# Wide second layer, outputs by halves and a rebuilt first stage in a routed mixture of experts

## What was changed

The second layer multiplies the high part of the hidden activations by the high and the low weights in one matmul of 512 columns (two pieces of 256 from places 4096 elements apart), the low part by the high weights in one of 256. Each half tile of 128 rows has its own bank of PSUM, sum, gate and output DMA. In the first stage ScalarE normalises pairs 1 to 7 in place of VectorE, routing stands behind the coefficients of the pair, the row buffer holds four pairs, the first pair is rotated with VectorE's multiply-add, and semaphores for small loads are separate. The first expert's load starts after pair 1 is rotated, its high half is copied in two pieces later, its low half is made by VectorE, and the second expert's load stands among the scatters. The first tile is loaded after four pairs, and its first layer stands ahead of the second tile's transposes. The diff, cut:

```diff
@@ -31,7 +31,8 @@
 MAXT = N * TOPK // ET + E - 1
 SURE = N * TOPK // ET
 
-EARLY = (2, 2, 1)
+EARLY = (4, 2, 1)
+RB = 4
...
-        rows = sb("rows", [P, GT, ROW])
+        rows = sb("rows", [P, RB * PT, ROW])
...
-        y_ps = [ps[:, 6, :], ps[:, 7, :]]
+        y_ps = [ps[:, 6 + r, :].rearrange("p (w d) -> p w d", d=D) for r in range(ETB)]
+        w_sides = wts[:].rearrange("p (s w e) -> p s w e", s=2, w=2)
...
+        def rows_of(g):
+
+            pairs = GROUPS[g]
+            return slice(pairs[0] % RB * PT, (pairs[-1] % RB + 1) * PT)
...
+        def first_before_next(s):
+
+            return isinstance(s, int) and s == 1
...
-                    (b2_all[:], exp_b2.rearrange("e d -> (e d)").partition_broadcast(P)),
...
-            sp.wait_ge(pad_ready, 2)
-            sp.dma_start(sent_tile(E * CAP), pad_rows[:]).then_inc(pads_fixed, 16)
-            sp.dma_start(out[N:N + ET, :].rearrange("(r p) d -> p r d", p=P), pad_rows[:, :, 0:D]).then_inc(pads_fixed, 16)
...
+                if n == 2:
+                    sp.wait_ge(pad_ready, 2)
+                    sp.dma_start(sent_tile(E * CAP), pad_rows[:]).then_inc(pads_fixed, 16)
+                    sp.dma_start(out[N:N + ET, :].rearrange("(r p) d -> p r d", p=P),
+                                 pad_rows[:, :, 0:D]).then_inc(pads_fixed, 16)
+                    sp.dma_start(b2_all[:], exp_b2.rearrange("e d -> (e d)").partition_broadcast(P)).then_inc(b2_in, 16)
...
+            load_early(4)
             load_early(2)
...
-            pool.wait_ge(x_in[1], 16)
+            pool.wait_ge(rotated, 2)
             load_expert(0)
...
-            pool.wait_ge(w_high, 1)
-            split_static(0)
-            pool.wait_ge(w_ready, 1)
-            load_expert(1)
...
             for g, pairs in enumerate(GROUPS):
                 pool.wait_ge(slots_ready, g + 1)
                 for n in pairs:
+                    if n == PAIRS - 3:
+                        pool.wait_ge(w_ready, 1)
+                        load_expert(1)
                     pool.wait_ge(rows_filled, n + 1)
-                    for i in range(n % 2 * PT, (n % 2 + 1) * PT):
+                    for i in range(n % RB * PT, (n % RB + 1) * PT):
                         for k in range(TOPK):
                             nc.gpsimd.indirect_dma_start(
                                 out=sent, out_offset=bass.IndirectOffsetOnAxis(ap=slot_u[:, k, i:i + 1], axis=0),
-                                in_=rows[:, i, :], in_offset=None).then_inc(rows_sent[n % 2], 16)
+                                in_=rows[:, i, :], in_offset=None).then_inc(rows_sent[n % RB], 16)
...
-                    pool.wait_ge(y_ready, t + 1 if isinstance(s, int) else outputs)
                     for r in range(ETB):
+                        pool.wait_ge(y_ready, t * ETB + r + 1 if isinstance(s, int) else outputs)
+                        if not isinstance(s, int):
+                            pool.reg_add(outputs, outputs, 1)
                         nc.gpsimd.indirect_dma_start(
                             out=out, out_offset=bass.IndirectOffsetOnAxis(ap=dest[:, i, r:r + 1], axis=0),
                             in_=y[:, i % 2, r, :], in_offset=None, compute_op=ALU.add).then_inc(added, 16)
...
                 for a in range(2):
-                    nc.scalar.mul(dst[:, :, a, :], src[:, :, a, :], cs[:, a, b:b + 1])
-                    last = nc.scalar.mul(side[:, :, a, :], src[:, :, a, :], sn[:, a, b:b + 1])
+                    last = nc.scalar.mul(dst[:, :, a, :], src[:, :, a, :], cs[:, a, b:b + 1])
+                    if n >= 1:
+                        last = nc.scalar.mul(side[:, :, a, :], src[:, :, a, :], sn[:, a, b:b + 1])
                 last.then_inc(scaled, 1)
+
+            def normalise(n):
+
+                act.wait_ge(shifts, n)
+                for i in range(PT):
+                    last = nc.scalar.activation(z[:, n % 2, i, :], xr[:, n % 3, i, :], ACT.Identity,
+                                                bias=shift[:, n % 2, i:i + 1], scale=rs[:, n % 2, 0, i:i + 1])
+                last.then_inc(normed, 1)
...
+            def high_half(e, h):
+
+                act.wait_ge(stage_in, 32 * (e + 1))
+                cols = slice(h * (WE // 2), (h + 1) * (WE // 2))
+                return nc.scalar.copy(wts[:, 2 * e * WE + cols.start:2 * e * WE + cols.stop], stage[:, cols])
...
-
-            act.wait_ge(stage_in, 32)
-            nc.scalar.copy(wts[:, 0:WE], stage[:]).then_inc(w_high, 1)
-            inverse_roots(1)
             products(2, 0)
             products(2, 1)
-
+            inverse_roots(1)
             act.wait_ge(soft_in, 1)
             nc.scalar.activation(soft[:, 1], soft[:, 0], ACT.Exp, scale=-1.0).then_inc(soft_ex, 1)
             act.wait_ge(soft_p1, 1)
             nc.scalar.activation(soft[:, 2], soft[:, 1], ACT.Ln).then_inc(soft_ln, 1)
+            normalise(1)
             apply_norm(0)
-            for n in range(2, PAIRS + 1):
+            for n in range(2, PAIRS):
                 if n + 1 < PAIRS:
                     products(n + 1, 0)
+                    products(n + 1, 1)
                 inverse_roots(n)
-                if n + 1 < PAIRS:
-                    products(n + 1, 1)
+                normalise(n)
+                apply_norm(n - 1)
+                fill_rows(n - 2)
                 if routed_at(n):
-                    fill_rows(n - 2)
                     gate_exp(routed_at(n) - 1)
-                    apply_norm(n - 1)
-                else:
-                    apply_norm(n - 1)
-                    if n == PAIRS:
-                        gate_exp(len(GROUPS) - 2)
-                    fill_rows(n - 2)
+                    if routed_at(n) == 1:
+                        high_half(0, 0)
+                    if routed_at(n) == 2:
+                        high_half(0, 1).then_inc(w_high, 1)
+            inverse_roots(PAIRS)
+            fill_rows(PAIRS - 2)
+            apply_norm(PAIRS - 1)
+            gate_exp(len(GROUPS) - 2)
             fill_rows(PAIRS - 1)
             gate_exp(len(GROUPS) - 1)
 
-            act.wait_ge(stage_in, 64)
-            nc.scalar.copy(wts[:, 2 * WE:3 * WE], stage[:]).then_inc(w_high, 1)
-
...
+                            if isinstance(t, int) and t == 0:
+                                high_half(1, 0)
+                                high_half(1, 1).then_inc(w_high, 1)
+
...
-                        act.wait_ge(y_biased, t + 1)
                         if later(s, 4):
                             act.wait_ge(added, (t - 1) * (16 * ETB))
                         for r in range(ETB):
-                            last = nc.scalar.mul(y[:, i % 2, r, :], y_raw[:, i % 2, r, :], gate[:, i, r:r + 1])
-                        last.then_inc(y_ready, 1)
+                            act.wait_ge(y_biased, t * ETB + (r + 1))
+                            nc.scalar.mul(y[:, i % 2, r, :], y_raw[:, i % 2, r, :],
+                                          gate[:, i, r:r + 1]).then_inc(y_ready, 1)
...
+            def rotate_first(j):
+
+                src, dst = (v[:, 2 * j:2 * j + 2, :].rearrange("p i (g a r) -> p (i g) a r", a=2, r=2)
+                            for v in (xin[:, 0], xr[:, 0]))
+                dve.wait_ge(scaled, j + 1)
+                for a in range(2):
+                    nc.vector.scalar_tensor_tensor(dst[:, :, a, 0], src[:, :, a, 1], sn[:, a, j:j + 1], dst[:, :, a, 0],
+                                                   ALU.mult, ALU.add)
+                    last = nc.vector.scalar_tensor_tensor(dst[:, :, a, 1], src[:, :, a, 0], minus_sn[:, a, j:j + 1],
+                                                          dst[:, :, a, 1], ALU.mult, ALU.add)
+                if j == 1:
+                    last.then_inc(rotated, 1)
+                    dve.wait_ge(rotated, 1)
...
+            def token_shift(n):
+                nc.vector.scalar_tensor_tensor(shift[:, n % 2, :], mv[:, :, 0], -1.0, rs[:, n % 2, 0, :], ALU.mult,
+                                               ALU.mult).then_inc(shifts, 1)
...
                 for n in pairs:
-                    if n >= 2:
-                        dve.wait_ge(rows_sent[n % 2], 16 * TOPK * PT * (n // 2))
-                nc.vector.tensor_copy(rows[:, tt, D + E], tok[:, tt])
+                    if n >= RB:
+                        dve.wait_ge(rows_sent[n % RB], 16 * TOPK * PT * (n // RB))
+                nc.vector.tensor_copy(rows[:, rr, D + E], tok[:, tt])
...
-            rotate(0)
+                nc.vector.tensor_copy(slot_u[:, :, rr], slot_f[:, :, tt]).then_inc(slots_ready, 1)
+
+            def low_halves(e):
+
+                for h in range(2):
+                    cols = slice(h * (WE // 2), (h + 1) * (WE // 2))
+                    hi = slice(2 * e * WE + cols.start, 2 * e * WE + cols.stop)
+                    lo = slice(hi.start + WE, hi.stop + WE)
+                    last = nc.vector.tensor_tensor(wts[:, lo], stage[:, cols], wts[:, hi], ALU.subtract)
```

(160 more changed lines are left out.)

213 lines of the change are left out of this document (98 added, 115 removed).

## What the kernel has to compute

```python
out = stack([x0*ct + x1*st, -x0*st + x1*ct, x2*cp + x3*sp, -x2*sp + x3*cp])   # rotation, pairs of features
h = (x - mu) * rsqrt(var + 1e-05) * ln_g + ln_b                               # per token
h_norm = (h - h.mean(1)) * rsqrt(h.var(1) + 1e-08)                            # per feature, over a sequence
h = h_norm * gamma[:, None, :] + beta[:, None, :]                             # gamma, beta: small style network
probs = softmax(h_flat @ router_w); gates, idx = top_k(probs, 2); gates = gates / gates.sum(-1)
hid = relu(einsum('nd,edf->nef', h_flat, exp_w1) + exp_b1)
eout = einsum('nef,efd->ned', hid, exp_w2) + exp_b2
return x + einsum('ned,ne->nd', eout, combine)
```

## The kernel as it stood

| | |
|---|---|
| time, median of 3 runs | 604.57 us (602.06 to 604.58) |
| profiled execution, its time | 604.43 us |
| profiled execution, its span | 602.8 us |
| TensorE (PE) busy | 510.0 us, 85% |
| VectorE (DVE) busy | 328.5 us, 54% |
| ScalarE (ACT) busy | 254.6 us, 42% |
| GpSimd (POOL) busy | 316.4 us, 52% |
| mean granted TensorE clock | 0.988 |

### One profiled run, no edit

The page is one execution under the profiler, slowest core; times in us unless marked ns, Lnnn a source line. Parts: engine busy times, 40 slices in busy tenths (PEclk is TensorE's granted clock), DMA queues, the critical chain, the costliest instruction groups (busy, mean ns, idle before and its releaser), DMA issues.

```text
span 602.8 us, 13323 instructions
## 1 busy us (share of the span) xinstructions
PE 510.0 (85%) x4010; PEld 502.6 (83%) x4011; DVE 328.5 (54%) x806; ACT 254.6 (42%) x549; POOL 316.4 (52%) x307
## 2 busy tenths in 40 slices
PE   0446836437899999999999999999999999999991
PEld 0345735436899999999999999999999999999991
DVE  2799967647644527436643654275527462745430
ACT  5646633333234353544444445444453535343330
POOL 4262757577924258349443934494359425742224
PEclk9999999999799999999999999999999999999997
DMA  6753733238552323531732264226422542222113
GB/s 185 291 182 118 238 107 134 73 118 225 131 175 45 66 37 102 115 53 33 195 49 40 55 170 65 26 79 149 71 28 97 123 69 34 42 46 28 17 17 36
DMA packets 41740, 58.22 MB, mean 97 GB/s; under 512 B 5505, under 2 KB 35329, under 8 KB 41569
## 3 DMA queue, kind: packets, MB, share of 16 engines
q0 software_dynamic: 18208, 35.27, 25.7%
q1 hardware_dynamic: 23168, 22.38, 13.1%
q10 hardware_dynamic: 320, 0.04, 0.0%
HBM read 32.40 MB, written 25.28 MB: 96 GB/s over the span
## 4 chain that ended last, share of the span: by engine, by line
PE 74%; DVE 8%; DMA 6%; POOL 5%; issue 4%; ACT 2%; SPq 0%; POOLq 0%; ACTq 0%; DVEq 0%
PE ps L1127 36%; PE ps L1159 34%; POOL sent_rows L470 4%; PE ps L1110 3%; DMA stage<-in_L_cond_exp_w_dram 2%; DVE z L795 1%; DMA sent_rows<-rows,slot_u 1%; DMA xin<-in_x_dram 1%; DVE st_t L759 1%; DMA got<-sent_rows 1%; DVE st L751 1%; DMA out_dram<-y,dest 1%; ACT wts L597 1%; DVE xr L745 0%; ACT rows L574 0%
## 5 line engine op out<-in xcount | busy, mean ns | idle before, releaser
L494 POOL DMA_INDIRECT out_dram<-y,dest x74 | 122.6, 1656 | 206.8 <-ACT y L657 149.0
L1127 PE MATMUL ps<-hin_hi,wts 128*128 128x256 f32 x1184 | 223.5, 287 | 3.0 <-DVE hin_lo L943 1.6
L1159 PE MATMUL ps<-wts,hid_hi 128*128 x1184 | 214.6, 282 | 0.0
L1127 PEld LDWEIGHTS ps<-hin_hi,wts 128*128 128x128 f32 x1184 | 187.9, 192 | 5.1 <-issue 4.1
L1159 PEld LDWEIGHTS ps<-wts,hid_hi 128*128 128x128 f32 x1184 | 182.0, 188 | 0.0
L1127 PE MATMUL ps<-hin_lo,wts 128*128 128x256 f32 x592 | 168.1, 284 | 0.0
L1159 PE MATMUL ps<-wts,hid_lo 128*128 x592 | 166.5, 281 | 0.0
L645 ACT ACTIVATE hid<-ps,b 128x256 f32<-128x256 f32 x296 | 113.3, 489 | 76.6 <-DVE dest L956 64.4
L1127 PEld LDWEIGHTS ps<-hin_lo,wts 128*128 128x128 f32 x592 | 113.9, 192 | 0.0
L1159 PEld LDWEIGHTS ps<-wts,hid_lo 128*128 128x128 f32 x592 | 112.0, 189 | 0.0
L657 ACT ACTIVATE y<-y_raw,gate 128x256 f32<-128x256 f32 x74 | 33.7, 502 | 172.9 <-DVE y_raw L973 168.9
(11 more groups left out here) (166 smaller groups left out, 366.0 us busy)
## 6 DMA issues: line engine op xcount, KB each, us to landing
stage<-in_L_cond_exp_w_dram POOLq DMA_DIRECT2D x16, 1024.0 KB, 7.9
got<-sent_rows SPq DMA_DIRECT2D x37, 265.0 KB, 3.0
xin<-in_x_dram SPq DMA_DIRECT2D x8, 512.0 KB, 5.8
out_dram<-xr SPq DMA_DIRECT2D x8, 512.0 KB, 3.5
sent_rows<-pad_rows SPq DMA_DIRECT2D x9, 265.0 KB, 5.2
out_dram<-y,dest POOLq DMA_INDIRECT x74, 3.9
b_all<-in_L_cond_exp_b_dram SPq DMA_DIRECT2D x1, 1024.0 KB, 7.9
sent_rows<-rows,slot_u POOLq DMA_INDIRECT x64, 2.7
```

Of the source, the lines that this page charges most:

```text
L494: nc.gpsimd.indirect_dma_start(out=out, out_offset=bass.IndirectOffsetOnAxis(ap=dest[:, i, r:r + 1], axis=0), in_=y[:, i % 2, r, :], in_of ...
L1127: last = nc.tensor.matmul(hid_ps[:, k // 2, (k % 2) * ET:(k % 2 + 1) * ET], wts[:, off:off + P], part[:, i, tokens], start=(c == 0 and w = ...
L1159: last = nc.tensor.matmul(y_ps[i][:, r * D:(r + 1) * D], part[:, i, tokens], wts[:, bass.ds(off, D)], start=(k == 0 and part is hid_hi and ...
```

## A guess before measuring

The prediction took TensorE to bound the main stage, whose start GpSimd's scatters pace. From 604.4 us it took 5 (wide layer), 18 (earlier start) and 1 (end): 580 us, 8 times in 10 between 570 and 593 us.

## On the chip

The edit saved 3.8% of the run time.

The changed kernel takes 580.89 us (median of 4 runs, 580.6 to 581.09), the kernel before 604.01 us beside it (median of 4). The ratio is 0.9622, 95% interval 0.9599 to 0.9646. The profiled execution has a span of 579.2 us, where that of before had 602.8 us: 23.6 us less.

The account below looks back on a forecast made before the run.

Parts of the forecast that it names:

- TensorE as unbroken: Main stage: TensorE runs unbroken from the transposes at 150.22 us; before that GpSimd's scatters pace the first stage.
- An earlier start: First stage: the main stage starts sooner as three things bring GpSimd's scatters forward and the first tile runs inside them; 18 us.
- The first expert out of the early path: First stage: the wait for the first expert's load and ScalarE's 3.60 us copy leave the early path; perhaps 8 us.
- VectorE relieved of normalising, and the row buffer of four pairs: First stage: VectorE's share per pair shrinks as ScalarE normalises, and four-pair buffer removes waits for buffers; 6 us more.
- The first tile's early load and first layer: Early rows and the swapped order let the first tile's first layer run inside the scatters; 4 us.
- Routing behind the coefficients: First stage: feeds the next pair sooner and the scatters later; about even.
- The wide second layer: Main stage: 16 fewer instructions a tile, same columns; guessed 0.13 us a tile, 5 us for 37 tiles.
- The end: After the main stage: outputs by halves shorten the end, 13 us with hardly any TensorE work, by 1 us.
- The slower way that was named: Second layer: two-piece moving operand read slower, 0.05 us for each of 592 wide matmuls, 30 us more, 615 us; slower 0.05.
- The milder one: First stage: second expert's load among the scatters and weight subtraction on VectorE eat half of the 18 us.

## Looking back

### Why the prediction was right, and which terms were mis-sized

The forecast was 580 us, measured were 580.89 us. The mechanism was right: a main stage bound by TensorE that starts sooner, and a small gain in each tile. That the number is right within 1 us is luck in part, since its terms missed in opposite ways: 18, 5 and 1 us were put in, 14.8, 7.3 and 2.1 us measured.

**Main cause.** The main stage, bound by TensorE, starts 14.8 us sooner (its third tile's transposes at 135.46 us in place of 150.22), and that is 63% of the 23.6 us that the profiled span lost. It starts when the rows of pair 6, the last but one, have been scattered by GpSimd, have landed and are loaded again. GpSimd's pace did not change (1.27 us from one scatter to the next), but its first scatter began 7.3 us sooner, pair 6's last one 10.7 us sooner, and from there to the transposes it took 4.1 us less. With a row buffer of two pairs in place of four, the change lost 9.5 us (590.41 us). With the first expert loaded and split early as before, it lost 5.0 us (585.94 us). With the first tile loaded late as before, it lost 2.0 us (582.87 us). The three losses together, 16.5 us, are more than the 14.8 us, so they do not simply add up. The forecast also took TensorE as unbroken from the third tile's transposes on. It waited once more there (1.5 us after, 1.6 us before), and its granted clock was 0.50 until some 143 us after and 158 us before; as both kernels have this, the difference keeps its size.

**An earlier start, put at 18 us: 14.8 us.** Of its items:
- The first expert out of the early path was put at 8 us. It measured 5.0 us. With only the load and ScalarE's copy early again the kernel took 585.12 us, 4.2 us more, most of it the copy (3.70 us). The forecast missed what else the old order did there: beside GpSimd's subtraction, VectorE's operations on 8 elements took 0.65 us in place of 0.17, which delayed the first scatter by another 4.65 us. Only 0.8 us of that shows at the end, as in that kernel the second expert's load no longer stood among the scatters, where it took 2.0 us, and the scatters ran closer behind each other.
- VectorE relieved of normalising, and the row buffer of four pairs, were put at 6 us together. The buffer alone is 9.5 us. With two pairs in it, longer waits between the groups put pair 6's last scatter 7.0 us later. The table of tiles also came 17 us later, and ScalarE's copy of the second expert's weights, which stands behind it, held the second tile's first layer until 146.78 us (138.07 us with four pairs). How the 9.5 us divide was not run alone. The forecast had the first of these, as removed waits, and not the second. Normalising on ScalarE is worth nothing: with it back on VectorE the kernel took 580.53 us. The term left out ScalarE's side: with the work VectorE is busy for 18.6 of 20 us in that stretch, but ScalarE, once it has taken it over, for 18.0 of 20, and a pair takes as long as before.
- The first tile's early load and first layer were put at 4 us for time saved on TensorE. They measured 2.0 us, and TensorE had the time anyway: without them it still stood idle for 3.65 us ahead of the third tile. What differs is the third tile's load, which came 3.9 us after pair 6's last scatter, and 7.1 us without them; two tile loads stood right ahead of the writes of padding rows there, but that they are the cause was not tried.
- Routing behind the coefficients was put at nothing, the separate small loads and the first pair's rotation were not put in, and none of these was run alone. With the first expert handled wholly as before, the first scatter began at 58.5 us, 1.8 us later than in the kernel before, so they do not show as an earlier first scatter.

**The wide second layer, put at 5 us by a guess: 7.3 us.** With two narrow matmuls again in place of each wide one the kernel took 588.26 us, and its span was 7.3 us longer. The step was right in kind: the time goes by columns, with a small cost per instruction. An undisturbed tile takes 0.13 us less with the wide layer, just what was guessed, or 8 ns for each of the 16 instructions gone. That makes 4.4 us of the 411.19 - 404.79 = 6.4 us over 34 tiles. The other 2 us are longer single tiles in the narrow kernel, above all its last five, and 0.9 us come behind the last tile's transposes; what holds these was not traced. The Trainium skill, page "TensorE: Matmul & The Clock Gate", section "Back-to-back issue gap", puts the gap of a single matmul at 262 cycles for 256 columns and 518 for 512, and says that in a stream of loads and matmuls the spacing is set by both. Six cycles saved for each wide matmul would be 2.5 ns at 2.4 GHz, 1.5 us for 592 by that page's figures, an estimate; the undisturbed tiles show about three times that, and the measurement decides. Whether the weight load or the matmul sets the rest was not run.

**The end, put at 1 us: 2.1 us.** From the last tile's transposes the narrow kernel, which has the outputs by halves, needed 39.85 us, the kernel before 41.92 us. The first half's sum and output no longer wait for the second. GpSimd's first output of the last tile waits for the landing of the tile before's output in both (3.20 and 3.02 us), and that output leaves sooner. This was read from the traces and not run alone.

**The slower way that was named**, a moving operand in two distant pieces read more slowly, did not come: three products' worth of columns take 0.35 us wide (0.23 + 0.12) and 0.36 us narrow. The milder one, the second expert's load among the scatters and the subtraction of weights on VectorE, came in small part: the load takes 2.0 us between two scatters, and VectorE's subtraction, 4.48 us from 97.78 us on, falls into a group of scatters that runs until 117.7 us, behind which the next scatter does not wait.

### What to carry to other kernels

Where a fixed-pace producer ends in a stage that is full, ask when its first item starts, what makes it wait, and when the last one has landed; a buffer twice as deep (9.5 us here) was worth more than moving work from one nearly full engine to another (nothing here). Look also at what stands behind a late item in each engine's order: a copy of 3.75 us on ScalarE came to hold TensorE once the table ahead of it was late. Before work is put on GpSimd, see what VectorE does at that moment, above all chains of short operations. In a full matmul stage the gain of wider matmuls is read from the time of a tile (0.13 us of some 11.9 here) and not from TensorE's busy share, which was 99.8 us of 100 with the wide layer and 100.0 with the narrow one.

### What was not expected of the hardware

- Beside GpSimd's subtractions of 128x256 elements (16 in 11.0 us, 0.69 us each), VectorE's operations on 4 or 8 elements with two tensor inputs took 0.60 to 0.77 us, about one per GpSimd instruction, against 0.15 to 0.17 us alone. The Trainium skill, page "SBUF — State Buffer", section "SBUF: two separate sides", calls the pair of ports that the two engines share an exclusive lock, held for the whole instruction; the equal lengths agree with that, and no run here tries another cause.
- The third tile's load, which needs pair 6's rows, came 3.9 us after pair 6's last scatter was issued in the changed kernel, where the scatter itself took 3.1 us to land. It was 6.2 us with the row buffer of two pairs, 7.1 us with the first tile loaded late, and 8.0 us in the kernel before (138.91 to 146.95 us). Four writes of padding rows run beside these scatters in every one of the kernels; in the changed one the last of them was issued 2.3 us ahead of pair 6's last scatter, in the kernel before it was issued behind it.
